# Six units of one channel group in the hand-over of h, and a new order of four engines for them

## The chip, the cores and the metric

One core of a Trainium2 chip runs the whole program in one launch. The metric is the device time of that launch in microseconds (us). Five engines work side by side, each through a list of instructions of its own and in that order: TensorE (PE in the profile, its weight loads are PEld), VectorE (DVE), ScalarE (ACT), GpSimd (POOL) and SyncE (SP, which issues the DMAs). They meet only at semaphores: an instruction waits until a counter has reached a value, and adds to a counter when it is done.

## The reference

Input x is 32 images of 96 channels by 32 x 32 pixels. First comes an attention block with a small convolutional MLP, then a block whose core is a convolutional non-negative factorisation, then a token MLP. Only the factorisation is touched. Cut to it:

```
wp = abs(w) / max(sum(abs(w)), eps)        # 96 x 16 x 3 x 3, 6 channel groups of 16
x  = x / max(x.sum(channels), eps)
h  = 1/96 everywhere
repeat 25 times:
    recon = conv3x3(h, wp transposed, groups=6)
    nu    = x / max(recon, eps)
    h     = h * conv3x3(nu, wp, groups=6)
    h     = h / max(h.sum(channels), eps)   # the sum runs over all six groups
```

## The kernel before

The attention stage comes first, then the factorisation (function `nnmf`), then the token MLP. In the factorisation an image is cut into 4 x 2 patches, and the 8 patches times 16 channels of one group fill the 128 partitions; two images are one chunk, and a tile is then one group of one chunk, 128 x 512 for h and 128 x 612 for x and nu (with a rim). Four pairs of chunks are worked off one after the other; the two chunks of a pair take turns, so that one does its matmuls while the sum of the other is formed. One **item** is one iteration of one chunk: 50 items to a pair, 200 in all. Three pairs run in a loop over one written-out body of 50 steps, the fourth is written out behind it.

For one item and group k these operations follow one another (the names are those of the functions and are used below; the number behind is the group):

- TensorE `recon_near` k and `recon_far` k (L397): the reconstruction into one of two PSUM buffers (k even, k odd), 24 matmuls each. `recon_near` k waits for `nu_low` k-2, the last reader of its buffer, and for h. Between near and far stands a drain of TensorE where the far half follows at once (last argument True); where other work lies between, a wait on a semaphore.
- VectorE `weigh` k (L330): x / recon is prepared in PSUM. ScalarE `logarithm` k and `nu_high` k (L241, L246): nu as exp of a negative logarithm, high half in 16 bits. VectorE `residual` k and `nu_low` k (L336, L341): the low half.
- TensorE `corr_near` p and `corr_far` p (L404): the correction for the two groups 2p and 2p+1, each in two parts of 12 matmuls; they need both groups' nu_low and free result buffers.
- VectorE `update` k (L353, in the first iteration of a pair L351): h times the correction.
- GpSimd `add` k (L203): the six groups' h is summed up; TensorE `sum_up` (L473, L475) sums over the channels; ScalarE `clamp_sum`, `log_sum`, `exp_sum` (L258, L263, L268) and VectorE `sum_back`, `refine_sum` (L358, L363) make the reciprocal.
- Then h is handed on in **units**: GpSimd `normalise` (L209) multiplies by the reciprocal, ScalarE `split` (L253) makes the 16-bit high half, GpSimd `low` (L220) the 16-bit rest, and the first `recon_near` of that unit, two items later, waits for its semaphore `h_lo`. Units were groups 0, 1, 2-3 and 4-5.

The order of each engine is written out by hand in a function `step` for each of them. There i0 is the item whose reconstruction runs, i1 the item before it, i2 the one before that; so i1's update, sum and hand-over lie among i0's reconstruction. A step is the time from one `recon_near` 0 to the next. At the end of a pair (`LAST`) `low` only sets new start values, SyncE loads the next x (L150) and stores h once all units are normalised (L165, L154).

Of the kernel before, what the change touches and what calls it, by code (L numbers as in the profile page):

```python
# [22 lines left out]
GROUPS, GC = 6, 16  # L23
# [14 lines left out]
def nnmf(nc, Wc, x_dram, h_dram):  # L38
# [10 lines left out]
    with ctx:  # L49
# [33 lines left out]
        h_stored = [sem(f"h_stored{u}") for u in (0, 1)]  # L83
        pe_go = sem("pe_go")
        pool_go = sem("pool_go")
        UNIT = (slice(0, 1), slice(1, 2), slice(2, 4), slice(4, 6))
        recon, weighed, logged, nu_hi, nu_back, nu_lo = map(sem, ("recon", "weighed", "logged", "nu_hi", "nu_back", "nu_lo"))
        recon_half, corr_half = map(sem, ("recon_half", "corr_half"))
        ratio, h_raw, summed, total, s_clamp, s_log, s_inv, s_back, s_refined = map(sem, ("ratio", "hraw", "summed", "total", "sclamp", "slog", "sinv", "s_back", "s_refined"))
# [87 lines left out]
        @block.gpsimd  # L177
        def _(pool):
            pool.memset(ident[:, :], 0.0).then_inc(mask_step, 1)
            pool.wait_ge(mask_step, 1)  # L180
            pool.affine_select(out=ident[:, :], in_=ident[:, :], compare_op=ALU.not_equal, fill=1.0, base=0,
                               pattern=[[-1, 128]], channel_multiplier=1).then_inc(id_done, 1)

            pool.memset(blk[:, :, :], 1.0 / H_SCALE).then_inc(mask_step, 1)
            pool.wait_ge(mask_step, 2)
            pool.affine_select(out=blk[:, :, :], in_=blk[:, :, :], compare_op=ALU.is_ge, fill=0.0, base=0,
                               pattern=[[-GC, 8], [0, GC]], channel_multiplier=1).then_inc(mask_step, 1)
            pool.wait_ge(mask_step, 3)
            pool.affine_select(out=blk[:, :, :], in_=blk[:, :, :], compare_op=ALU.is_ge, fill=0.0, base=GC - 1,
                               pattern=[[GC, 8], [0, GC]], channel_multiplier=-1).then_inc(blk_done, 1)  # L190

            def start_h(e, c, n):
                g = UNIT[n]
                e.memset(hh[c][:, g, :].bitcast(F32), hi)
                e.memset(hl[c][:, g, :].bitcast(F32), lo).then_inc(h_lo[n], 1)

            @only
            def add(e, it, g):
                c = chunk(it)
                need(e, h_raw, count(it, 6, g + 1))  # L200
                if g > 1:
                    need(e, summed, count(it, 4, g - 1))
                e.tensor_tensor(acc[c][:, :], (acc[c][:, :] if g > 1 else hf[c][:, 0, :]), hf[c][:, g, :], ALU.add).then_inc(summed, 1)  # L203

            @only
            def normalise(e, it, n):
                c, g = chunk(it), UNIT[n]
                need(e, s_refined, count(it, 1, 1))
                e.tensor_tensor(hf[c][:, g, :], hf[c][:, g, :], sr[c][:, :].unsqueeze(1).broadcast_to((128, g.stop - g.start, A_COLS)), ALU.mult).then_inc(h_norm[n], 1)  # L209

            @only
            def low(e, it, n):
                c, g = chunk(it), UNIT[n]
                if it[2] >= LAST:
                    need(e, recon, count(it, 6, g.stop))
                    e.sem_inc(pool_go, 1)
                    start_h(e, c, n)
                else:
                    need(e, h_hi[n], count(it, 1, 1, LAST))
                    e.tensor_tensor(hl[c][:, g, :], hf[c][:, g, :], hh[c][:, g, :], ALU.subtract).then_inc(h_lo[n], 1)  # L220

            def step(t, k, b):
                i0, i1, i2 = (back(t, k, b, lag) for lag in range(3))
                add(pool, i0, 1); low(pool, i1, 1); add(pool, i0, 2); low(pool, i1, 2); add(pool, i0, 3); add(pool, i0, 4)
                normalise(pool, i1, 3); low(pool, i1, 3); normalise(pool, i0, 1); normalise(pool, i0, 0); normalise(pool, i0, 2)
                low(pool, i0, 0)

            for c in (0, 1):
                for n in range(len(UNIT)):
                    start_h(pool, c, n)  # L230
            schedule(pool, step)

        @block.scalar
        def _(act):
            act.preload_act_table_set("natural_log_exp_and_others")
            act.wait_ge(zeroed, 2)

            @only
            def logarithm(e, it, k):
                need(e, weighed, count(it, 6, k + 1))  # L240
                e.activation(half(yy[k % RING][:, :]), Pv[k % 2], ACT.Ln).then_inc(logged, 1)  # L241

            @only
            def nu_high(e, it, k):
                need(e, logged, count(it, 6, k + 1))
                e.activation(flat_nu(nh, k), yy[k % RING][:, :], ACT.Exp, scale=-1.0).then_inc(nu_hi, 1)  # L246

            @only
            def split(e, it, n):
                if it[2] < LAST:  # L250
                    c, g = chunk(it), UNIT[n]
                    need(e, h_norm[n], count(it, 1, 1))
                    e.activation(hh[c][:, g, :], hf[c][:, g, :], ACT.Copy).then_inc(h_hi[n], 1)  # L253

            @only
            def clamp_sum(e, it):
                need(e, total, count(it, 1, 1))
                e.activation(sc[:, :], PS[:, :], ACT.Relu, bias=low_c[:, 0:1]).then_inc(s_clamp, 1)  # L258

            @only  # L260
            def log_sum(e, it):
                need(e, s_clamp, count(it, 1, 1))
                e.activation(sy[:, :], sc[:, :], ACT.Ln, bias=low_c[:, 1:2]).then_inc(s_log, 1)  # L263

            @only
            def exp_sum(e, it):
                need(e, s_log, count(it, 1, 1))
                e.activation(sy[:, :], sy[:, :], ACT.Exp, scale=-1.0).then_inc(s_inv, 1)  # L268

            def step(t, k, b):  # L270
                i0, i1, i2 = (back(t, k, b, lag) for lag in range(3))
                logarithm(act, i0, 0); nu_high(act, i0, 0); logarithm(act, i0, 1); nu_high(act, i0, 1); logarithm(act, i0, 2)
                nu_high(act, i0, 2); clamp_sum(act, i1); split(act, i2, 3); log_sum(act, i1); exp_sum(act, i1); logarithm(act, i0, 3)
                nu_high(act, i0, 3); logarithm(act, i0, 4); nu_high(act, i0, 4); split(act, i1, 0); logarithm(act, i0, 5)
                nu_high(act, i0, 5); split(act, i1, 1); split(act, i1, 2)
            schedule(act, step)

        @block.vector
        def _(dve):
# [58 lines left out]
            @only  # L338
            def nu_low(e, it, k):
                need(e, nu_back, count(it, 6, k + 1))  # L340
                e.scalar_tensor_tensor(half(flat_nu(nl, k)), Pv[k % 2], 1.0, half(flat_nu(nh, k)),  # L341
                                       ALU.subtract, ALU.mult, reverse0=True).then_inc(nu_lo, 1)
# [22 lines left out]
            def step(t, k, b):  # L365
                i0, i1, i2 = (back(t, k, b, lag) for lag in range(3))
                weigh(dve, i0, 0); update(dve, i1, 3); residual(dve, i0, 0); nu_low(dve, i0, 0); update(dve, i1, 4); weigh(dve, i0, 1)
                update(dve, i1, 5); weigh(dve, i0, 2); residual(dve, i0, 1); nu_low(dve, i0, 1); residual(dve, i0, 2); nu_low(dve, i0, 2)
                weigh(dve, i0, 3); sum_back(dve, i1); refine_sum(dve, i1); residual(dve, i0, 3); nu_low(dve, i0, 3); weigh(dve, i0, 4)
                update(dve, i0, 0); update(dve, i0, 1); weigh(dve, i0, 5); residual(dve, i0, 4); nu_low(dve, i0, 4); residual(dve, i0, 5)  # L370
                update(dve, i0, 2); nu_low(dve, i0, 5)
            schedule(dve, step)

        @block.tensor
        def _(pe):
# [100 lines left out]

            def step(t, k, b):
                i0, i1, i2 = (back(t, k, b, lag) for lag in range(3))
                recon_near(pe, i0, 0); recon_far(pe, i0, 0, True); corr_near(pe, i1, 2, 0); corr_near(pe, i1, 2, 1); recon_near(pe, i0, 1)
                corr_far(pe, i1, 2, 0, False); corr_far(pe, i1, 2, 1, False); recon_far(pe, i0, 1, False); recon_near(pe, i0, 2)  # L480
                recon_far(pe, i0, 2, True); sum_up(pe, i1); recon_near(pe, i0, 3); recon_far(pe, i0, 3, True); corr_near(pe, i0, 0, 0)
                corr_near(pe, i0, 0, 1); corr_far(pe, i0, 0, 0, True); recon_near(pe, i0, 4); corr_far(pe, i0, 0, 1, False)
                recon_far(pe, i0, 4, False); recon_near(pe, i0, 5); recon_far(pe, i0, 5, True); corr_near(pe, i0, 1, 0)
                corr_near(pe, i0, 1, 1); corr_far(pe, i0, 1, 0, True); corr_far(pe, i0, 1, 1, False)
            schedule(pe, step)

# [1088 lines left out]
```

## Time and profile before

| | us |
|---|---|
| median of three runs | 6859.09 (6857.15 to 6867.15) |
| the profiled execution | 6863.22 |
| its span | 6861.5 |
| busy TensorE, VectorE, ScalarE, GpSimd | 6285.6, 5498.5, 3813.5, 4758.8 |

Busy time is the union of an engine's instructions; register, semaphore and wait instructions are not in it. Matmuls are pipelined and their ends are modelled, so a busy TensorE need not be at its peak. Two instructions of VectorE, ScalarE or GpSimd that follow each other without a wait overlap in the rows by up to 0.1 us. In the timelines a row is one instruction or several equal ones that follow each other; the bracket tells how long the engine was idle before it and what ended that, where it was more than some 0.1 us.

### The profile page before, as it was taken

The page shows a single profiled execution, that of the slowest core. Times are in us where ns is not written, and L with a number is a line of the kernel's source. Part 1 is how long each engine was busy: PE and PEld are TensorE (multiplying, and loading weights), DVE is VectorE, ACT ScalarE, POOL GpSimd, SP SyncE. Part 2 cuts the span into 40 slices and gives each one's busy share as a digit, 9 for nine tenths or more (in the row PEclk, how much of TensorE's full clock was granted, in tenths as well). Part 3 has the DMA queues.
Part 4 walks back from the last instruction along what each step waited for, and adds up shares of the span by engine and source line. Part 5 has one row for each costly group of instructions (what it writes and reads, how often), then busy time and mean ns, then how long its engine had stood idle before and what let it go on. Part 6 is the DMA issues. An engine that isn't in the chain of part 4 may idle for free. (4 is left out here: it accounts for less than half of the span.)

```text
span 6861.5 us, 230479 instructions
## 1 busy us (share of the span) xinstructions
PE 6285.6 (92%) x97977; PEld 3597.3 (52%) x97977; DVE 5498.5 (80%) x8000; ACT 3813.5 (56%) x5690; POOL 4758.8 (69%) x3268
## 2 busy tenths in 40 slices
PE   7999999999959999999999998999999999996887
PEld 3444444444425556555555655556555656564333
DVE  5666666666658888888888888888888888886998
ACT  3444444444416666665666665666665666664776
POOL 2333333333318888888888887888888888886776
PEclk9999999999979999999999999999999999998999
DMA  0000000000010000000000001000001000001221
GB/s 15 20 25 19 19 24 19 23 19 24 17 41 3 3 3 3 3 19 27 3 3 3 3 3 44 3 3 3 3 3 43 3 3 3 3 3 50 68 70 55
DMA packets 92457, 120.14 MB, mean 18 GB/s; under 512 B 23696, under 2 KB 73136, under 8 KB 91568
## 3 DMA queue, kind: packets, MB, share of 16 engines
q1 hardware_dynamic: 91568, 106.87, 5.4%
q8 instruction: 730, 11.96, 0.7%
q14 instruction: 159, 1.30, 0.1%
HBM read 53.67 MB, written 52.79 MB: 16 GB/s over the span
## 5 line engine op out<-in xcount | busy, mean ns | idle before, releaser
L241 ACT ACTIVATE nn_yy<-nn_P 128x612 f32<-128x612 f32 x1200 | 817.0, 681 | 1658.4 <-DVE nn_P L330 1640.4
L397 PE MATMUL nn_P<-nn_hh,nn_w 64*64 64x256 f16 x38400 | 1533.9, 273 | 220.0 <-DVE nn_nl L341 109.5
L209 POOL TENSOR_TENSOR nn_hf<-nn_hf,nn_sr 128x512 f32<-128x512 f32 (+1 forms) x800 | 1439.8, 1821 | 155.2 <-DVE nn_sr L363 155.2
L220 POOL TENSOR_TENSOR nn_hl<-nn_hf,nn_hh 128x512 f16<-128x512 f32 (+1 forms) x768 | 1266.7, 1649 | 312.2 <-ACT nn_hh L253 303.3
L397 PEld LDWEIGHTS nn_P<-nn_hh,nn_w 64*64 64x64 f16 x38400 | 1018.4, 106 | 839.2 <-issue 671.5
L404 PE MATMUL nn_P<-nn_nh,nn_w 64*64 64x512 f16 x19200 | 1314.5, 379 | 79.4 <-DVE nn_nl L341 9.9
L1104 PE MATMUL at_PC<-at_xp,at_w1T 97*128 97x512 f16 x5184 | 1235.8, 383 | 0.3 <-POOL at_xp L762 0.3
L330 DVE SCALAR_TENSOR_TENSOR nn_P<-nn_P,nn_xs 128x612 f32<-128x612 f32 x1200 | 960.8, 801 | 236.1 <-PE nn_P L397 213.1
L336 DVE TENSOR_TENSOR nn_P<-nn_P,nn_nh 128x612 f32<-128x612 f32 x1200 | 960.3, 800 | 213.0 <-ACT nn_nh L246 206.1
L397 PE MATMUL nn_P<-nn_hl,nn_w 64*64 64x256 f16 x19200 | 992.1, 270 | 3.7 <-issue 3.6
L341 DVE SCALAR_TENSOR_TENSOR nn_nl<-nn_P,nn_nh 128x612 f16<-128x612 f32 x1200 | 952.2, 794 | 34.4
L246 ACT ACTIVATE nn_nh<-nn_yy 128x612 f16<-128x612 f32 x1200 | 856.1, 713 | 37.9
L1104 PEld LDWEIGHTS at_PC<-at_xp,at_w1T 97*128 97x128 f16 x5184 | 495.0, 97 | 658.3 <-issue 89.4
L404 PEld LDWEIGHTS nn_P<-nn_nh,nn_w 64*64 64x64 f16 x19200 | 550.8, 105 | 523.0 <-issue 326.7
L203 POOL TENSOR_TENSOR nn_acc<-nn_acc,nn_hf 128x512 f32<-128x512 f32 x600 | 764.3, 1274 | 78.8 <-DVE nn_hf L353 46.6
L353 DVE TENSOR_TENSOR nn_hf<-nn_P,nn_hf 128x512 f32<-128x512 f32 x1152 | 767.8, 680 | 6.2 <-PE nn_P L404 5.7
L404 PE MATMUL nn_P<-nn_nl,nn_w 64*64 64x512 f16 x9600 | 751.8, 375 | 0.5 <-issue 0.2
L253 ACT ACTIVATE nn_hh<-nn_hf 128x512 f16<-128x512 f32 (+1 forms) x768 | 618.1, 828 | 0.0
L397 PEld LDWEIGHTS nn_P<-nn_hl,nn_w 64*64 64x64 f16 x19200 | 597.1, 107 | 7.7 <-issue 7.0
L404 PEld LDWEIGHTS nn_P<-nn_nl,nn_w 64*64 64x64 f16 x9600 | 323.9, 106 | 186.5 <-issue 6.9
L743 POOL TENSOR_TENSOR at_hd<-at_hd 128x512 f16<-128x512 f32 x96 | 120.7, 1258 | 286.4 <-DVE at_hd L934 281.6
L203 POOL TENSOR_TENSOR nn_acc<-nn_hf 128x512 f32<-128x512 f32 x200 | 255.7, 1278 | 70.8 <-DVE nn_hf L351 67.5
(208 smaller groups left out, 7352.9 us busy)
## 6 DMA issues: line engine op xcount, KB each, us to landing
xn_scratch<-at_xb SPq DMA_DIRECT2D x128, 114.8 KB
nn_xs<-xn_scratch SPq DMA_DIRECT2D x48, 306.0 KB, 3.1
at_x<-in_x SPq DMA_DIRECT2D x32, 384.0 KB, 3.3
x_scratch<-at_x SPq DMA_DIRECT2D x64, 192.0 KB, 2.1
h_scratch<-nn_hf SPq DMA_DIRECT2D x48, 256.0 KB, 2.9
ml_xt<-x_scratch SPq DMA_DIRECT2D x32, 384.0 KB, 4.3
ml_ht<-h_scratch SPq DMA_DIRECT2D x128, 96.0 KB
out<-ml_ot SPq DMA_DIRECT2D x64, 192.0 KB, 2.1
```

The costliest lines, as they stand in the source:

```text
L203: e.tensor_tensor(acc[c][:, :], (acc[c][:, :] if g > 1 else hf[c][:, 0, :]), hf[c][:, g, :], ALU.add).then_inc(summed, 1)
L209: e.tensor_tensor(hf[c][:, g, :], hf[c][:, g, :], sr[c][:, :].unsqueeze(1).broadcast_to((128, g.stop - g.start, A_COLS)), ALU.mult).then_i ...
L220: e.tensor_tensor(hl[c][:, g, :], hf[c][:, g, :], hh[c][:, g, :], ALU.subtract).then_inc(h_lo[n], 1)
L241: e.activation(half(yy[k % RING][:, :]), Pv[k % 2], ACT.Ln).then_inc(logged, 1)
L246: e.activation(flat_nu(nh, k), yy[k % RING][:, :], ACT.Exp, scale=-1.0).then_inc(nu_hi, 1)
L330: e.scalar_tensor_tensor(Pv[k % 2], Pv[k % 2], EPS * H_SCALE * W_SCALE, half(xs[chunk(it)][:, k, :, :].rearrange("p i n -> p (i n)")), ALU ...
L336: e.tensor_tensor(Pv[k % 2], Pv[k % 2], half(flat_nu(nh, k)), ALU.mult).then_inc(nu_back, 1)
L341: e.scalar_tensor_tensor(half(flat_nu(nl, k)), Pv[k % 2], 1.0, half(flat_nu(nh, k)), ALU.subtract, ALU.mult, reverse0=True).then_inc(nu_lo, 1)
L353: e.tensor_tensor(hf[c][:, g, :], P2[:, g % 3, :], hf[c][:, g, :], ALU.mult).then_inc(h_raw, 1)
L397: return pe.matmul(out[:, 0:AC, rows_y] if near else out[:, 1:BC, rows_y], w1[rows, wp, a, 1 if near else 0, k, cols], (hh, hl)[dp][u][row ...
L404: return pe.matmul(P2[cols, g % 3, :], w2[rows, wp, a, 1 if near else 0, g, cols], src[:, :, 0:AC, :] if near else src[:, :, 1:BC, :], sta ...
L1104: mm = e.matmul(PC[u % 2][:, :], w1T[wp_][:, c, tap, :], xp[q][dp][:, 16 * h + dy:16 * h + dy + 16, dx:dx + HW], start=(tap, wp_, dp) == ( ...
```

## The change

The units become six, one for each group. `normalise`, `split` and `low` are then called six times an item on tiles of one group, and each `recon_near` waits for its own group's `h_lo`; SyncE waits for six `h_norm` before it stores. The lists of the four engines are written anew:

```
-        UNIT = (slice(0, 1), slice(1, 2), slice(2, 4), slice(4, 6))
+        UNIT = tuple(slice(g, g + 1) for g in range(GROUPS))
 gpsimd
-  add(i0,1); low(i1,1); add(i0,2); low(i1,2); add(i0,3); add(i0,4)
-  normalise(i1,3); low(i1,3); normalise(i0,1); normalise(i0,0); normalise(i0,2)
-  low(i0,0)
+  add(i0,1); low(i1,2); add(i0,2); normalise(i1,3); normalise(i1,5); add(i0,3)
+  add(i0,4); low(i1,3); normalise(i1,4); low(i1,4); low(i1,5); normalise(i0,1)
+  normalise(i0,0); normalise(i0,2); low(i0,1); low(i0,0)
 scalar
-  logarithm 0; nu_high 0; logarithm 1; nu_high 1; logarithm 2
-  nu_high 2; clamp_sum(i1); split(i2,3); log_sum(i1); exp_sum(i1); logarithm 3
-  nu_high 3; logarithm 4; nu_high 4; split(i1,0); logarithm 5
-  nu_high 5; split(i1,1); split(i1,2)
+  logarithm 0; nu_high 0; split(i2,3); logarithm 1; nu_high 1
+  split(i2,5); logarithm 2; nu_high 2; clamp_sum(i1); split(i2,4); log_sum(i1)
+  exp_sum(i1); logarithm 3; nu_high 3; split(i1,1); logarithm 4
+  nu_high 4; split(i1,0); logarithm 5; nu_high 5; split(i1,2)
 vector (only the end)
-  update(i0,2); nu_low(i0,5)
+  nu_low(i0,5); update(i0,2)
 tensor
-  recon_near 0; recon_far 0 drain; corr_near(i1,2) both parts; recon_near 1
-  corr_far(i1,2) both, no drain; recon_far 1 no drain; recon_near 2
-  recon_far 2 drain; sum_up(i1); recon_near 3; recon_far 3 drain; corr_near(i0,0,0)
-  corr_near(i0,0,1); corr_far(i0,0,0) drain; recon_near 4; corr_far(i0,0,1)
-  recon_far 4 no drain; recon_near 5; recon_far 5 drain; corr_near(i0,1,0)
+  recon_near 0; recon_far 0 drain; recon_near 1; corr_near(i1,2) both parts
+  corr_far(i1,2) both, drain; recon_far 1 no drain; recon_near 2
+  recon_far 2 drain; sum_up(i1); recon_near 3; recon_far 3 drain; corr_near(i0,0,0)
+  recon_near 4; corr_near(i0,0,1); recon_far 4 no drain; corr_far(i0,0,0) no drain
+  corr_far(i0,0,1); recon_near 5; recon_far 5 drain; corr_near(i0,1,0)
   corr_near(i0,1,1); corr_far(i0,1,0) drain; corr_far(i0,1,1)
```

(Arguments are shortened here: where no item is named it is i0. The function bodies are unchanged.)

## Rows read from the trace of the kernel before

**Rows 1.** The factorisation's stretch: length, busy us (instructions) by engine, TensorE clock, DMA.
```profile
2050.00:6300.00 4250.00, 3922.18 (x87044) 2522.33 (x87036) 3745.69 (x5192) 2589.30 (x3762) 3691.47 (x2424) 1.00 0.03 8
```

**Rows 2.** Line L473, whole run; durations in ns, first and last start.
```profile
L473 PE MATMUL nn_PS<-nn_acc,nn_blk x400: 592/697/889, 2069.4 to 6288.8; 128*128 128x512 f32 x134
```

**Rows 3.** TensorE in time order, two steps: start, length, line, operation, tiles.
```profile
4012.59 0.63 PE L397 MATMUL nn_P<-nn_hh,nn_w 64*64 64x256 f16 x16
...
4039.51 0.63 PE L397 MATMUL nn_P<-nn_hh,nn_w 64*64 64x256 f16 x16
...
4041.45 1.13 PE L473 MATMUL nn_PS<-nn_acc,nn_blk 128*128 128x512 f32 x2
4042.41 1.02 PE L475 MATMUL nn_PS<-nn_hf,nn_blk 128*128 128x512 f32 x2
4043.94 0.63 PE L397 MATMUL nn_P<-nn_hh,nn_w 64*64 64x256 f16 x16 [0.51 <-DVE nn_nl L341]
...
4047.86 0.61 PE L397 MATMUL nn_P<-nn_hh,nn_w 64*64 64x256 f16 x16
...
4049.16 0.62 PE L397 MATMUL nn_P<-nn_hh,nn_w 64*64 64x256 f16 x16
...
4049.88 0.63 PE L397 MATMUL nn_P<-nn_hh,nn_w 64*64 64x256 f16 x16
...
4050.85 0.63 PE L397 MATMUL nn_P<-nn_hh,nn_w 64*64 64x256 f16 x16
...
4051.54 1.06 PE L404 MATMUL nn_P<-nn_nh,nn_w 64*64 64x512 f16 x16
...
4053.16 1.06 PE L404 MATMUL nn_P<-nn_nh,nn_w 64*64 64x512 f16 x16
...
4054.53 0.63 PE L397 MATMUL nn_P<-nn_hh,nn_w 64*64 64x256 f16 x16
```

**Rows 4.** VectorE in time order, the second of these steps.
```profile
4038.57 0.80 DVE L341 SCALAR_TENSOR_TENSOR nn_nl<-nn_P,nn_nh 128x612 f16<-128x612 f32 x1
...
4043.00 0.80 DVE L341 SCALAR_TENSOR_TENSOR nn_nl<-nn_P,nn_nh 128x612 f16<-128x612 f32 x1
...
4045.80 0.80 DVE L330 SCALAR_TENSOR_TENSOR nn_P<-nn_P,nn_xs 128x612 f32<-128x612 f32 x1 [0.47 <-PE nn_P L397]
...
4048.94 0.80 DVE L341 SCALAR_TENSOR_TENSOR nn_nl<-nn_P,nn_nh 128x612 f16<-128x612 f32 x1
4050.05 0.80 DVE L330 SCALAR_TENSOR_TENSOR nn_P<-nn_P,nn_xs 128x612 f32<-128x612 f32 x1 [0.32 <-PE nn_P L397]
...
4051.96 0.79 DVE L330 SCALAR_TENSOR_TENSOR nn_P<-nn_P,nn_xs 128x612 f32<-128x612 f32 x1
...
4053.49 0.80 DVE L341 SCALAR_TENSOR_TENSOR nn_nl<-nn_P,nn_nh 128x612 f16<-128x612 f32 x1
```

**Rows 5.** Factorisation by line and shape: busy us, mean ns | idle before.
```profile
L209 POOL TENSOR_TENSOR nn_hf<-nn_hf,nn_sr 128x1024 f32<-128x1024 f32 x399 | 945.7, 2370 | 0.0
...
L220 POOL TENSOR_TENSOR nn_hl<-nn_hf,nn_hh 128x1024 f16<-128x1024 f32 x384 | 821.2, 2139 | 300.0 <-ACT nn_hh L253 300.0
...
L209 POOL TENSOR_TENSOR nn_hf<-nn_hf,nn_sr 128x512 f32<-128x512 f32 x400 | 500.1, 1271 | 155.2 <-DVE nn_sr L363 155.2
L220 POOL TENSOR_TENSOR nn_hl<-nn_hf,nn_hh 128x512 f16<-128x512 f32 x384 | 445.5, 1160 | 12.2 <-ACT nn_hh L253 3.4
L253 ACT ACTIVATE nn_hh<-nn_hf 128x1024 f16<-128x1024 f32 x384 | 400.5, 1043 | 0.0
...
L253 ACT ACTIVATE nn_hh<-nn_hf 128x512 f16<-128x512 f32 x384 | 235.6, 614 | 0.0
```

**Rows 6.** GpSimd in time order, the same step.
```profile
4038.71 2.68 POOL L203 TENSOR_TENSOR nn_acc<-nn_acc,nn_hf 128x512 f32<-128x512 f32 x2
...
4045.23 2.14 POOL L220 TENSOR_TENSOR nn_hl<-nn_hf,nn_hh 128x1024 f16<-128x1024 f32 x1 [1.53 <-ACT nn_hh L253]
4048.01 4.86 POOL L209 TENSOR_TENSOR nn_hf<-nn_hf,nn_sr 128x512 f32<-128x512 f32 x3 [0.63 <-DVE nn_sr L363]
```

More of the change, by code:

```diff
@@ L223, in step @@
                 i0, i1, i2 = (back(t, k, b, lag) for lag in range(3))
-                add(pool, i0, 1); low(pool, i1, 1); add(pool, i0, 2); low(pool, i1, 2); add(pool, i0, 3); add(pool, i0, 4)
-                normalise(pool, i1, 3); low(pool, i1, 3); normalise(pool, i0, 1); normalise(pool, i0, 0); normalise(pool, i0, 2)
-                low(pool, i0, 0)
+                add(pool, i0, 1); low(pool, i1, 2); add(pool, i0, 2); normalise(pool, i1, 3); normalise(pool, i1, 5); add(pool, i0, 3)
+                add(pool, i0, 4); low(pool, i1, 3); normalise(pool, i1, 4); low(pool, i1, 4); low(pool, i1, 5); normalise(pool, i0, 1)
+                normalise(pool, i0, 0); normalise(pool, i0, 2); low(pool, i0, 1); low(pool, i0, 0)
             for c in (0, 1):
@@ L271, in step @@
                 i0, i1, i2 = (back(t, k, b, lag) for lag in range(3))
[L272 to L275, printed above, removed]
+                logarithm(act, i0, 0); nu_high(act, i0, 0); split(act, i2, 3); logarithm(act, i0, 1); nu_high(act, i0, 1)
+                split(act, i2, 5); logarithm(act, i0, 2); nu_high(act, i0, 2); clamp_sum(act, i1); split(act, i2, 4); log_sum(act, i1)
+                exp_sum(act, i1); logarithm(act, i0, 3); nu_high(act, i0, 3); split(act, i1, 1); logarithm(act, i0, 4)
+                nu_high(act, i0, 4); split(act, i1, 0); logarithm(act, i0, 5); nu_high(act, i0, 5); split(act, i1, 2)
             schedule(act, step)
@@ L370, in step @@
                 update(dve, i0, 0); update(dve, i0, 1); weigh(dve, i0, 5); residual(dve, i0, 4); nu_low(dve, i0, 4); residual(dve, i0, 5)
-                update(dve, i0, 2); nu_low(dve, i0, 5)
+                nu_low(dve, i0, 5); update(dve, i0, 2)
             schedule(dve, step)
@@ L478, in step @@
                 i0, i1, i2 = (back(t, k, b, lag) for lag in range(3))
-                recon_near(pe, i0, 0); recon_far(pe, i0, 0, True); corr_near(pe, i1, 2, 0); corr_near(pe, i1, 2, 1); recon_near(pe, i0, 1)
-                corr_far(pe, i1, 2, 0, False); corr_far(pe, i1, 2, 1, False); recon_far(pe, i0, 1, False); recon_near(pe, i0, 2)
+                recon_near(pe, i0, 0); recon_far(pe, i0, 0, True); recon_near(pe, i0, 1); corr_near(pe, i1, 2, 0); corr_near(pe, i1, 2, 1)
+                corr_far(pe, i1, 2, 0, True); corr_far(pe, i1, 2, 1, False); recon_far(pe, i0, 1, False); recon_near(pe, i0, 2)
                 recon_far(pe, i0, 2, True); sum_up(pe, i1); recon_near(pe, i0, 3); recon_far(pe, i0, 3, True); corr_near(pe, i0, 0, 0)
-                corr_near(pe, i0, 0, 1); corr_far(pe, i0, 0, 0, True); recon_near(pe, i0, 4); corr_far(pe, i0, 0, 1, False)
-                recon_far(pe, i0, 4, False); recon_near(pe, i0, 5); recon_far(pe, i0, 5, True); corr_near(pe, i0, 1, 0)
+                recon_near(pe, i0, 4); corr_near(pe, i0, 0, 1); recon_far(pe, i0, 4, False); corr_far(pe, i0, 0, 0, False)
+                corr_far(pe, i0, 0, 1, False); recon_near(pe, i0, 5); recon_far(pe, i0, 5, True); corr_near(pe, i0, 1, 0)
                 corr_near(pe, i0, 1, 1); corr_far(pe, i0, 1, 0, True); corr_far(pe, i0, 1, 1, False)
```

## The prediction

> **What bounds the kernel now.** I read the busy table first, then the factorisation by itself, then one step of it engine by engine. Over the factorisation the reader is to see four engines that are all well filled and none that is full: in 4250 us TensorE is busy 3922, VectorE 3746, GpSimd 3691, ScalarE 2589, at the full clock [rows 1]. So no busy time sets the pace, a chain of hand-overs does. The 200 items' sums start between 2069.4 and 6288.8 us [rows 2], 199 steps of 21.20 us on average. Two ordinary steps that follow each other take (4054.53 - 4012.59) / 2 = 20.97 us [rows 3]. The difference, 0.23 us a step or 46 us in all, lies in disturbed steps and in the ends of the pairs.
>
> From here on a time such as 49.88 stands for 4049.88. Of the second step I want the chain from one recon_near 0 to the next. recon_near 3 starts at 43.94 after 0.51 us of idleness that nu_low 1 ended [rows 3]; nu_low 1 began at 43.00 and took 0.80 [rows 4], so the release took 0.14. recon_near 5 at 49.88 follows in the same way from nu_low 3 (48.94 + 0.80 + 0.14) [rows 3, 4]. Between them stand recon 3, weigh 3, logarithm, exponential, residual and nu_low 3, and ahead of them the like chains of groups 0 and 1. That is the two-buffer rule: a reconstruction needs the buffer that the group two before it held. From recon_near 5 on TensorE works nearly without a gap: recon_far 5 at 50.85, corr_near of pair 1 at 51.54, corr_far at 53.16, the next recon_near 0 at 54.53 [rows 3]. What the reader is not to see is a wait of TensorE for h: the hand-over of h, which the new units make finer, ends no wait on this chain. So any gain has to come from the new orders.
>
> **Part 1, the first half of a step (recon_near 1 put ahead of the correction of the item before; a drain in place of a wait).** Up to recon_near 3 the chain goes through nu_low 0 and nu_low 1, and VectorE's list there is unchanged. TensorE does the same matmuls in another order up to recon_far 1. I value this at nothing; what hides it is that recon_near 2 waits for nu_low 0 in any case (38.57 + 0.80 + 0.14 = 39.51) [rows 3, 4]. At the end of VectorE's list nu_low 5 and update 2 change places: the earlier one gains, the later one loses at most one instruction of 0.80 us [rows 4]. Their reader, the correction of groups 4 and 5, now stands behind a recon half of 0.65 us (below) and so has most of that to spare: nothing.
>
> **Part 2, the second half (recon 4 drawn ahead of most of the correction of groups 0 and 1).** From recon_near 4 at 47.86 to recon_far 4 at 49.16 TensorE issues one recon half and one part of a correction, 1.30 us, so 0.65 us each [rows 3]. From corr_near to corr_far with its drain pass 53.16 - 51.54 = 1.62 us, two parts and 0.32 for the drain. Before, recon_near 4 had the second part of corr_near, a drain and the first part of corr_far ahead of it; now it has none of them and can start 1.62 us earlier, near 46.24, and recon_far 4 near 47.54. weigh 4 no longer waits: its 0.32 us of idleness for TensorE [rows 4] goes. What is late next is weigh 5: it needs recon_far 5, which cannot move (nu_low 3), and by the distance of weigh 4 from recon_far 4 (50.05 - 49.16 = 0.89) it starts at 50.85 + 0.89 = 51.74 and not at 51.96 [rows 3, 4]. So 0.22 us is left of it, and nu_low 4 ends at 54.07 and not at 54.29. The next recon_near 0 waits for nu_low 4 and started 0.24 behind it; by that it could come at 54.31. But TensorE's own work ends later: corr_far at 53.16 plus two parts of 0.65 is 54.46. Before it was 54.53, so 0.07 us are gained. A little more comes from update 0, which is 0.3 earlier and which corr_near of pair 1 needs (51.54 is 0.69 behind recon_far 5, and a half takes 0.65). I take 0.08 us a step. The ends are 0, if something else holds recon_near 0, and 0.22, VectorE's whole gain.
>
> **Part 3, the finer units.** GpSimd: in each of two operations two double tiles become four single ones: normalise 4 x 1271 - 2 x 2370 = 344 ns more, low 4 x 1160 - 2 x 2139 = 362 ns [rows 5]. Together 0.70 us a step, beside 1.53 + 0.63 = 2.16 us of idleness [rows 6]: hidden, so long as the order leaves it there. ScalarE: 4 x 614 - 2 x 1043 = 0.37 us [rows 5] beside some 39% of idleness [rows 1]. The split of group 5 now stands between nu_high 1 and logarithm 2 and delays nu_low 2 by up to 0.61 us; behind nu_low 2 VectorE is idle for 0.47 us ahead of weigh 3 [rows 4]. So 0 to 0.14 us stay uncovered; I take 0, the nearer end, as ScalarE's instructions overlap by some 0.05 to 0.1 us where none waits, twice here. exp_sum gets that 0.61 from in front and 0.43 back, as the split behind clamp_sum is now a single tile. Without such cover each 0.1 us costs 199 x 0.1 = 20 us.
>
> **Part 4, the added waits.** recon_near 3 and recon_near 5 now wait for h_lo too, behind nu_low, on the chain itself. The trace has both prices: recon_near 2 has such a second wait and starts 0.14 us behind nu_low 0, as recon_near 3 and 5 do with one wait; recon_near 0 has it too and starts 0.24 behind nu_low 4 [rows 3, 4]. So 0 to 0.10 us each; I take 0, as TensorE's own work already accounts for 0.17 of recon_near 0's 0.24. The Trainium skill (Perfetto Trace Analysis, Identifying Dependency Chains) says that an instruction which waits for several engines may get extra EventSemaphore instructions put in front of it; recon_near 2 speaks against a price for it here, recon_near 0 does not exclude one. By that rule the result would be the third case below.
>
> **The ends of pairs.** There `low` only sets start values, and the store of h waits for the last unit; the last normalise comes later in the list but the cheap `low`s in front of it make up for that: nothing.
>
> **Sum.** 199 x 0.08 = 16 us; I take 15, since disturbed steps need not gain. The profiled execution took 6863.2 us (span 6861.5), so it would take 6848; the median of the runs is 4.1 lower, 6859.1, so 6844.
>
> **The rivals.** 0.2% of the time, about what a measurement of this kernel can tell from none, is 13.7 us: faster means below 6845.4, slower above 6872.8.
>
> *The gain is given back on GpSimd (no change, 6860).* Its list now puts normalise 3 and 5 ahead of the last two adds. Two adds take 2.68 us from the first's start [rows 6], and two normalises of 1.27 in place of one `low` of 2.14 [rows 5] put sum_up from 41.45 to about 41.9. It lasts until 42.41 + 1.02 = 43.43 [rows 3], then 43.9, and recon_near 3 is due at 43.94: hardly anything to spare. Then clamp_sum, split 4 (0.61), low 4 (1.16): h of group 4 arrives near 46.5, when recon_near 4 could have started at 46.24; TensorE is then ready for recon_near 5 at 46.6 + 5 x 0.65 = 49.85, due at 49.88. Two places with under 0.1 us to spare; late by 0.08 there, the gain is gone. For it: the narrow numbers. Against it: the estimates are the strict ones, and GpSimd's durations hardly vary.
>
> *The second waits cost their 0.10 (slower, 6881).* Place: recon_near 3 and 5, both on the chain. 2 x 0.10 - 0.08 = 0.12 us a step, 199 times, 22 us with all kept: 6859 + 22 = 6881. It decides from 0.04 each on, where it eats the gain; from about 0.075 each (2 x 0.075 - 0.08 = 0.07, times 199 is 14) the kernel is measurably slower. For it: recon_near 0. Against it: recon_near 2.
>
> *More than the typical step shows (faster, 6829).* recon_near 0's release is now 0.15 us ahead of TensorE's own work, so late releases there, part of the 46 us in disturbed steps, are hidden too: another third of them, 15 us.
>
> **How the numbers follow.** Forecast 45% (its own range 6836 to 6852, a little over half of it below 6845.4), given back on GpSimd 25% (6852 to 6873), second waits 15% (6870 to 6895), more gain 15% (6822 to 6836). Faster: 0.45 x 0.6 + 0.15 + a little = 0.43; slower: 0.15 and a little of the second case = 0.18; the rest 0.39. The range 6826 to 6884 leaves out about a tenth on each side or less.
>
> **What would show it.** Ordinary steps of 20.89 us; weigh 4 without idleness; recon_near 0 at 1.30 behind corr_far, not 1.37; recon_near 3 and 5 still 0.14 behind nu_low 1 and 3; sum_up some 0.45 us later in the step and recon_near 3 not released by it. It is wrong if recon_near 3, 4 or 5 are found waiting for h or for the sum, if the 0.14 has become 0.24, or if GpSimd has no idleness left in a step.

## The result, and the profile after

The changed kernel took 6894.7 us (median of 5 runs, 6890.2 to 6902.0) where the kernel before took 6864.9 beside it: a ratio of 1.0047, 95% interval 1.0032 to 1.0062. It is slower by about 30 us; forecast were 15 less. The profiled execution has a span of 6888.5 us against 6861.5.

First the same view as [rows 1], the factorisation's stretch (length, busy us and instructions by engine, TensorE's clock), and the line of [rows 2]:

```profile
2050.00:6300.00 4250.00, 3921.49 (x86840) 2507.78 (x86836) 3779.77 (x5176) 2659.89 (x4139) 3782.57 (x3208) 1.00 0.03 8
```
```profile
L473 PE MATMUL nn_PS<-nn_acc,nn_blk x400: 592/697/906, 2068.7 to 6315.9; 128*128 128x512 f32 x134
```

Both views end at 6300 us, so the end of the changed kernel's factorisation is not in its line. Up to there the clock is the same and TensorE is as busy; the last sum now starts at 6315.9 and not at 6288.8. All of the 27 us lies in the factorisation. ScalarE does more (2660 us against 2589), and so does GpSimd, as two lines by shape show against [rows 5] (1277 and 1163 ns for the single tiles, no double ones left):

```profile
L209 POOL TENSOR_TENSOR nn_hf<-nn_hf,nn_sr 128x512 f32<-128x512 f32 x1188 | 1490.4, 1277 | 153.6 <-DVE nn_sr L363 153.6
L220 POOL TENSOR_TENSOR nn_hl<-nn_hf,nn_hh 128x512 f16<-128x512 f32 x1152 | 1323.1, 1163 | 216.4 <-ACT nn_hh L253 216.0
```

Next an undisturbed step, TensorE in time order, the answer to [rows 3]; recon_near 0 is at 5500.03 and again at 5520.88:

```profile
5500.03 0.62 PE L397 MATMUL nn_P<-nn_hh,nn_w 64*64 64x256 f16 x16
...
5501.65 0.61 PE L397 MATMUL nn_P<-nn_hh,nn_w 64*64 64x256 f16 x16
...
5502.31 1.04 PE L404 MATMUL nn_P<-nn_nh,nn_w 64*64 64x512 f16 x16
...
5505.23 0.62 PE L397 MATMUL nn_P<-nn_hh,nn_w 64*64 64x256 f16 x16
...
5505.95 0.63 PE L397 MATMUL nn_P<-nn_hh,nn_w 64*64 64x256 f16 x16
...
5508.39 1.12 PE L473 MATMUL nn_PS<-nn_acc,nn_blk 128*128 128x512 f32 x2 [0.63 <-POOL nn_acc L203]
5509.35 1.02 PE L475 MATMUL nn_PS<-nn_hf,nn_blk 128*128 128x512 f32 x2
5510.38 0.63 PE L397 MATMUL nn_P<-nn_hh,nn_w 64*64 64x256 f16 x16
...
5512.96 0.63 PE L397 MATMUL nn_P<-nn_hh,nn_w 64*64 64x256 f16 x16
...
5516.32 0.63 PE L397 MATMUL nn_P<-nn_hh,nn_w 64*64 64x256 f16 x16
...
5519.56 1.10 PE L404 MATMUL nn_P<-nn_nh,nn_w 64*64 64x512 f16 x16
...
5520.88 0.65 PE L397 MATMUL nn_P<-nn_hh,nn_w 64*64 64x256 f16 x16
```

VectorE in the same step (compare [rows 4]): nu_low 0, nu_low 1, nu_low 3, weigh 4, nu_low 4. And GpSimd (compare [rows 6]): the last two adds, and low 4 and 5.

```profile
5505.01 0.80 DVE L341 SCALAR_TENSOR_TENSOR nn_nl<-nn_P,nn_nh 128x612 f16<-128x612 f32 x1
...
5509.44 0.80 DVE L341 SCALAR_TENSOR_TENSOR nn_nl<-nn_P,nn_nh 128x612 f16<-128x612 f32 x1
...
5515.38 0.80 DVE L341 SCALAR_TENSOR_TENSOR nn_nl<-nn_P,nn_nh 128x612 f16<-128x612 f32 x1
5516.09 0.79 DVE L330 SCALAR_TENSOR_TENSOR nn_P<-nn_P,nn_xs 128x612 f32<-128x612 f32 x1
...
5519.72 0.79 DVE L341 SCALAR_TENSOR_TENSOR nn_nl<-nn_P,nn_nh 128x612 f16<-128x612 f32 x1
```
```profile
5505.64 2.70 POOL L203 TENSOR_TENSOR nn_acc<-nn_acc,nn_hf 128x512 f32<-128x512 f32 x2
...
5511.69 2.29 POOL L220 TENSOR_TENSOR nn_hl<-nn_hf,nn_hh 128x512 f16<-128x512 f32 x2 [1.01 <-ACT nn_hh L253]
```

This step takes 20.85 us, a little less than forecast. So an undisturbed step does not explain the loss. I took the starts of all recon_near 0, 2, 3 and 5 in the trace and summed the distances over 198 steps. Half of the steps before were under 21.09 us, now 21.18; a quarter were over 21.21, now over 21.50; steps under 21.0 were 73, now 39. The fastest twentieth is unchanged (20.89, now 20.88). The sums, in us, with those of the experiments that follow:

| kernel | near 0 to 2 | 2 to 3 | 3 to 5 | 5 to next 0 | all |
|---|---|---|---|---|---|
| before | 1194.9 | 878.4 | 1181.0 | 944.3 | 4198.6 |
| after | 1215.9 | 880.3 | 1190.2 | 938.8 | 4225.3 |
| e1: after, first half old | 1192.2 | 882.7 | 1196.9 | 945.2 | 4216.9 |
| s2: after, second half old | 1229.8 | 889.7 | 1181.5 | 943.8 | 4244.9 |
| s3: after, both halves old | 1196.7 | 884.3 | 1180.8 | 939.6 | 4201.3 |
| e4: before, six units | 1194.8 | 882.2 | 1191.8 | 938.7 | 4207.5 |
| s1: after, cuts shifted | 1208.4 | 882.5 | 1199.6 | 937.6 | 4228.2 |
| g1: after, no add 4 | 1217.9 | 880.8 | 1192.6 | 933.0 | 4224.3 |
| s4: after, no drain | 1205.0 | 941.2 | 1192.5 | 942.5 | 4281.1 |
| s5: s4, weigh 1 first | 1201.4 | 896.8 | 1185.2 | 931.3 | 4214.8 |

Of the 26.7 us, 21.0 are in the first half of the step and 9.2 between recon_near 3 and 5; 5.5 come back behind recon_near 5. What stands there? TensorE's waits over the factorisation (what waited for what: us, times, longest), before and then after:

```profile
PE nn_P L397 <- DVE nn_nl L341: 104.5, 198, 2.5
PE nn_P L397 <- issue: 15.3, 22, 4.6
...
PE nn_PS L473 <- POOL nn_acc L203: 9.4, 29, 2.1
PE nn_P L404 <- issue: 5.5, 13, 0.9
```
```profile
PE nn_PS L473 <- POOL nn_acc L203: 77.3, 155, 1.5
PE nn_P L397 <- DVE nn_nl L341: 43.8, 118, 0.9
PE nn_P L397 <- issue: 27.2, 53, 4.4
PE nn_P L404 <- issue: 19.8, 48, 0.9
```

Two things changed. TensorE now waits ahead of sum_up for GpSimd where it used to wait behind it for nu_low 1: 121.1 us for both together against 113.9, little new time. And "issue", which means that no event in the trace explains the idleness, grew by 26.2 us, in about three times as many places. One such place, TensorE in time order, a step that begins at 2337.31 and takes 22.09 us; the last row is corr_near of pair 2:

```profile
2338.95 0.61 PE L397 MATMUL nn_P<-nn_hh,nn_w 64*64 64x256 f16 x16
2339.39 0.39 PE L397 MATMUL nn_P<-nn_hl,nn_w 64*64 64x256 f16 x8
2340.66 1.06 PE L404 MATMUL nn_P<-nn_nh,nn_w 64*64 64x512 f16 x16 [0.87 <-issue]
```

VectorE's last result that corr_near waits for is update 2, done at 2338.41 + 0.68 = 2339.09, ahead of the end of recon_near 1:

```profile
2338.41 0.68 DVE L353 TENSOR_TENSOR nn_hf<-nn_P,nn_hf 128x512 f32<-128x512 f32 x1
```

TensorE's weight loads stop too, and they wait for no other engine. The DMA view of 2338 to 2342 us, 40 slices of 0.1, shows one transfer, at 2338.4, on the queue that fetches TensorE's instructions:

```profile
2339.28 0.23 PEld L397 LDWEIGHTS nn_P<-nn_hl,nn_w 64*64 64x64 f16 x8
2340.65 0.58 PEld L404 LDWEIGHTS nn_P<-nn_nh,nn_w 64*64 64x64 f16 x16 [1.14 <-issue]
```
```profile
GB/s 0 0 0 0 164 0 0 0 0 0 0 0 0 0 0 0 0 0 0 0 0 0 0 0 0 0 0 0 0 0 0 0 0 0 0 0 0 0 0 0
```

Over the factorisation this queue has:

```profile
q8 instruction: 704, 11.53, 1.1%
```

11.53 MB in 704 packets is 16.4 KB each. A step has 899 TensorE instructions (436 matmuls, 436 weight loads, 27 waits, drains and the like), and 200 times 899 over 704 is 255: one packet for every 256 instructions, 3.5 a step and 3 instructions over. So the cuts between packets stand half a packet further in each next step, and for a while the same stall comes back in every second one: in the even steps 8 to 16 of the loop's three turns of 50 steps the first half takes 6.62 us on average, in the odd steps 7 to 15 6.00.

That gives the theory (S): TensorE runs out of instructions. A recon half issues 48 in 0.65 us, one of the two parts of a correction half 24 in the same time. The new first half has three recon halves in a row, 144 instructions in some 2 us, and behind them no wait any more in which the next packet could arrive. The rivals: the finer units cost time on GpSimd (G), or the new order waits for another engine (W).

### The profile page after: what moved, and what is told of

Read it like the earlier page. It is cut to its first block and busy times, and to the rows that moved or that the text cites. A ratio compares the mean times of both kernels' runs of the same rounds, so it can differ in the third digit from the quotient of the medians.

```text
span 6888.5 us, 231711 instructions
## 1 busy us (share of the span) xinstructions
PE 6300.9 (91%) x97977; PEld 3590.7 (52%) x97977; DVE 5540.7 (80%) x8000; ACT 3891.2 (56%) x6074; POOL 4867.0 (71%) x4092
## 5 line engine op out<-in xcount | busy, mean ns | idle before, releaser
L209 POOL TENSOR_TENSOR nn_hf<-nn_hf,nn_sr 128x512 f32<-128x512 f32 x1200 | 1505.3, 1277 | 158.4 <-DVE nn_sr L363 158.4
L220 POOL TENSOR_TENSOR nn_hl<-nn_hf,nn_hh 128x512 f16<-128x512 f32 x1152 | 1323.1, 1163 | 216.4 <-ACT nn_hh L253 216.0
L253 ACT ACTIVATE nn_hh<-nn_hf 128x512 f16<-128x512 f32 x1152 | 714.2, 620 | 321.0 <-POOL nn_hf L209 320.2
L404 PEld LDWEIGHTS nn_P<-nn_nh,nn_w 64*64 64x64 f16 x19200 | 566.9, 106 | 478.9 <-issue 289.1
```

What stands on the lines that cost most here:

```text
L404: return pe.matmul(P2[cols, g % 3, :], w2[rows, wp, a, 1 if near else 0, g, cols], src[:, :, 0:AC, :] if near else src[:, :, 1:BC, :], sta ...
```

## The experiments

All were timed in 5 rounds beside the kernel before; its median was 6868.6 us for e1 to e4, 6864.1 for s1 to s4 and 6866.6 for the last two.

**e1: the changed kernel with TensorE's first half in the old order.**

```
-  near 0; far 0 drain; near 1; corr_near(i1,2); corr_far(i1,2) drain; far 1
+  near 0; far 0 drain; corr_near(i1,2); near 1; corr_far(i1,2) no drain; far 1
```

> The changed kernel, but TensorE's first half of a step (up to recon_far 1) in the old order, with the wait on a semaphore instead of the drain. Theory S (instruction supply): the loss sits in the stretch from recon_near 0 to recon_near 2, where the two traces differ by 21 us in sum (1215.9 against 1194.9), and comes from three recon halves in a row, which use up instructions faster than they are brought in; this kernel then gains about 20 us on the changed one, near 6875 where before is 6865. Theory G (GpSimd): the later sum_up and the late h of group 4 are the loss; then this kernel stays at the changed one's time, within 5 us.

6887.4 us, ratio 1.0026 (1.0017 to 1.0035), between what S (6875) and G (the changed kernel's time) expected. The first half went back to 1192.2 us, all of its 23.7. But 15.5 came back elsewhere (2.4 at sum_up, 6.7 and 6.4 behind it). The place was right; that removing it brings all of it back was not.

**e2: the kernel before with the new first half**, VectorE's new end and, for it, split 1 and low 1 earlier.

```
-  near 0; far 0 drain; corr_near(i1,2); near 1; corr_far(i1,2) no drain; far 1     (tensor)
+  near 0; far 0 drain; near 1; corr_near(i1,2); corr_far(i1,2) drain; far 1
-  add(i0,1); low(i1,1); add(i0,2); ...; normalise(i0,2); low(i0,0)                (gpsimd)
+  add(i0,1); add(i0,2); ...; normalise(i0,2); low(i0,1); low(i0,0)
```

> The kernel before (four units) with only the new first half: recon_near 1 ahead of the correction, the drain, nu_low 5 ahead of update 2, and split 1 and low 1 earlier so that recon_near 1 has its h. Theory S: 15 to 25 us slower than before, in the stretch from recon_near 0 to recon_near 2. Theory G: no change, within 5 us.

6997.2 us, 1.0187 (1.0173 to 1.0201). The first half took 1213.2 (before 1194.9), as in the changed kernel. But the rest of the loss is my own edit's: low 1 ahead of low 0 behind a double normalise makes h of group 0 late, and behind recon_near 5 1069.3 us stand in place of 944.3. The wait, a line that neither kernel has:

```profile
PE nn_P L397 <- POOL nn_hl L220: 87.1, 160, 0.8
```

**e3: the kernel before with TensorE's new second half alone.**

```
-  corr_near(0) 2nd; corr_far(0) 1st drain; near 4; corr_far(0) 2nd; far 4; near 5
+  near 4; corr_near(0) 2nd; far 4; corr_far(0) no drain, both; near 5
```

> The kernel before with only TensorE's new second half (recon 4 ahead of most of the correction of groups 0 and 1). By the forecast's own sum: 15 us faster than before, ordinary steps of 20.89 us. By what the changed trace shows from recon_near 5 to the next recon_near 0 (938.8 against 944.3 us in sum): about 5 us faster. If the second half itself loses: slower than before by 5 us or more.

7033.3 us, 1.0240 (1.0226 to 1.0254). From recon_near 3 to 5 it took 1350.2 us in place of 1181.0: recon_near 4, drawn ahead, stands until the double low of groups 4 and 5 is done (in one step that ends at 4034.99, and recon_near 4 starts at 4035.09). Only the finer units make the new second half possible; valuing it by itself was a mistake in method.

**e4: the kernel before with six units**, the pairs done one after the other in the old places.

```
-  UNIT = (slice(0, 1), slice(1, 2), slice(2, 4), slice(4, 6))
+  UNIT = tuple(slice(g, g + 1) for g in range(GROUPS))
```

> The kernel before with six units and nothing else: each double normalise, split and low is two single ones that follow each other at the old place. Theory S and the forecast: hidden, within 5 us of before. Theory G: the 0.70 us a step more on GpSimd shows, 5 to 20 us slower.

6878.6 us, 1.0013 (1.0004 to 1.0022): 10 us slower, which is G's range in time. The place is another, though: two splits behind clamp_sum hold up exp_sum and logarithm 3 on ScalarE (recon_near 3 to 5: 1191.8). The changed kernel's order has one split there.

**s1: the same kernel with the cuts elsewhere.**

```
+            for _ in range(128):
+                pe.sem_inc(pe_go, 1)
             schedule(pe, step)
```

> The changed kernel with 128 further instructions (semaphore increments that nobody waits for) on TensorE ahead of the factorisation's loop, where the trace shows it waiting some 57 us anyway. Nothing in a step is touched; only the places at which TensorE's instruction stream is cut into its pieces of 256 (16384 bytes, each a packet of the instruction queue) move by half a piece. A step has 899 TensorE instructions, 3.5 pieces and 3, so the pieces of one step are then those of its neighbour before. Theory S (TensorE stands still for want of instructions): the stalls change places. In the changed kernel the first half of a step (recon_near 0 to recon_near 2) takes 6.62 us on average in the even steps 8 to 16, 58 to 66 and 108 to 116, and 6.00 in the odd steps 7 to 17 between them; here the even ones have about 6.0 and the odd ones about 6.6. The time stays at 6894 within 10 us, since each step has one of the two cuts either way. Theory W (a wait of the new order itself, on another engine's result): the same even steps have 6.6 as before, and the time is 6894 within 4.

The stalls changed places: the even steps now have 5.95 us, the odd ones 6.54 (6.62 and 6.00 before the shift). In this kernel the step at 2357.39, the fourteenth like the one at 2337.31 above, runs through, and the fifteenth stops:

```profile
2359.47 0.39 PE L397 MATMUL nn_P<-nn_hl,nn_w 64*64 64x256 f16 x8
2359.69 1.04 PE L404 MATMUL nn_P<-nn_nh,nn_w 64*64 64x512 f16 x16
...
2381.04 0.39 PE L397 MATMUL nn_P<-nn_hl,nn_w 64*64 64x256 f16 x7
2382.13 0.29 PE L397 MATMUL nn_P<-nn_hl,nn_w 64*64 64x256 f16 x1 [0.69 <-issue]
```

It stops between the seventh and the eighth of eight like matmuls, where the program has no wait at all. Theory W cannot do that.

The traces show it over the whole loop. Take as a stall every distance between the starts of two neighbouring matmuls that is over 0.25 us longer than the lower quartile at the same place of the step, leave out the stretch around sum_up, where TensorE waits for GpSimd, and count the instructions from the loop's start, 899 a step. Over the loop's 150 steps, 130 of the changed kernel's 149 stalls then fall into the same sixteenth of the packet, 66 us in all. In s1 it is 130 of 153, 72 us, in the sixteenth half a packet further on. In the kernel before it is 40 of 49, 23 us, in the same sixteenth as in the changed kernel: the stalls were there already, and the new order made three times as many of them.

The time was 6914.0 us, 1.0072 (1.0059 to 1.0086), 19 more than expected of both theories, since I had taken the 128 instructions as free. They are not, as they run behind the 57 us wait and not in it. The first reconstruction, ahead of the loop, had waited 3.08 us at 2035.91 in the changed kernel; here it stands

```profile
2056.97 1.07 PE L397 MATMUL nn_P<-nn_hh,nn_w 64*64 64x256 f16 x16 [22.94 <-issue]
```

Within the loop the sum is 4228.2 against 4225.3: shifted, not larger, as S says.

**s2 and s3: the changed kernel with TensorE's second half old, and with both halves old.**

```
-  near 4; corr_near(0) 2nd; far 4; corr_far(0) no drain, both; near 5
+  corr_near(0) 2nd; corr_far(0) 1st drain; near 4; corr_far(0) 2nd; far 4; near 5
```

> The changed kernel with the second half of TensorE's step (from corr_near 0 on) in the order of the kernel before; the first half stays new, the units and the other three engines stay as changed. The changed kernel lost 9.2 us of its trace between recon_near 3 and recon_near 5 and won 5.5 between recon_near 5 and the next recon_near 0. Theory S: the halves drawn ahead of a dense row are what stalls; the first stretch goes back to 1181 to 1186 us over 198 steps (from 1190), the loss of 21 us in the first half of the step stays (1216), and the time is 6885 to 6895. Theory G (the finer units as such cost: more runs on GpSimd and ScalarE): the stretch between recon_near 3 and 5 stays at 1190 as with the units alone (1192), and the time stays at 6895 to 6900, since the gain of 5.5 goes as well.

> The changed kernel with TensorE's whole order of the kernel before: six units and the new orders of ScalarE, VectorE and GpSimd alone. Theory S: all that the change lost comes from TensorE's two new halves; the stretch recon_near 0 to 2 has 1193 to 1197 us (1195 before), recon_near 3 to 5 has 1181 to 1186, and what is left is the small gain of 5 behind recon_near 5: 6855 to 6870, the kernel before or a little under. Theory G (units): 1190 between recon_near 3 and 5 and about 2 us more from sum_up on GpSimd: 6872 to 6882, as the units alone had (6878.6, 1.0013 of before).

s2: 6910.7 us, 1.0069 (1.0056 to 1.0083); s3: 6871.6 us, 1.0010 (1.0001 to 1.0020). With both halves old the loss is nearly gone: the units and the other three engines' orders cost 0.1%, TensorE's new order the rest. s3's time lies between the two expectations (up to 6870, from 6872); its stretch from recon_near 3 to 5, 1180.8 where G expected 1190, decides for S. With six units in the changed kernel's orders that stretch is 1181 where the second half is old (s2, s3) and 1185 to 1200 where it is new. s2's time missed: its first half got worse, not better (1229.8 against 1215.9).

Counted as above (900 instructions a step in e1, 898 in s2), the stalls at that place in the packet follow TensorE's order: 39 of 19 us with both halves old (s3), 76 of 51 us with the new first half (s2), 92 of 50 us with the new second half (e1). The sum of "issue" is a poorer measure: s3 has 52.7 us of it, most of it in 151 short waits ahead of corr_near 2. In the steps from 4010 us on they end 0.1 us behind update 2, now the last of VectorE's list (4017.15 + 0.68, corr_near 2 at 4017.93), so there they are waits for it.

**s4 and s5: no drain in the first half.** s4 puts recon_far 1 between corr_near 2 and corr_far 2, so that TensorE has 0.4 us to spare ahead of recon_near 2. s5 also has weigh 1 ahead of update 4 on VectorE.

```
-  corr_far(i1,2) drain; far 1; near 2        (tensor, s4 and s5)
+  far 1; corr_far(i1,2) no drain; near 2
-  update(i1,4); weigh 1                      (vector, s5)
+  weigh 1; update(i1,4)
```

> The changed kernel with recon_far 1 put ahead of corr_far 2, so that a half of other work stands between corr_near 2 and corr_far 2 and the drain between them (0.30 us of TensorE) becomes a wait for a half long done. TensorE then comes to recon_near 2 at 5.5 us of the step instead of 5.9, where nu_low 0 on VectorE lets it go at 5.9 only: 0.4 us of slack in the first half. Theory S: the supply stalls of the first half (43 us over 198 steps above the shortest 5.92) fall into this slack up to 0.4 each; recon_near 0 to 2 drops from 1216 to 1190 to 1198 us, and the time to 6870 to 6880, unless update 4, whose corr_far 2 now ends 0.3 us later, is late and gives 0.1 us a step (20 us) back on VectorE: then 6885 to 6900. Theory W (the loss is a wait on VectorE's or GpSimd's results): no gain, 6893 to 6915.

> The order without the drain in the first half again, and on VectorE weigh 1 ahead of update 4 (with recon_far 1 drawn ahead, weigh 1's input is there 1.0 us before corr_far 2 ends). Without this swap the stretch from recon_near 2 to 3 had grown from 880 to 941 us: update 4 waited for corr_far 2 until 6.03 us of the step instead of 5.71, and weigh 1 and all of nu_low 1's chain were queued behind it. If that was the cause, the stretch falls to 885 to 905 (nu_low 1 no later than in the changed kernel, sum_up some 0.5 us later, since update 4 now follows weigh 1), and the time from 6944 to 6885 to 6905. If it was TensorE's supply or another wait, it stays above 925 and the time above 6925. The first half (recon_near 0 to 2) stays at 1200 to 1210 by theory S.

s4: 6944.5 us, 1.0115 (1.0099 to 1.0130), outside every expectation. The first half gave back 10.9 us and not 18 to 26, and from recon_near 2 to 3 61 were lost: corr_far 2 ends later, update 4 waits for it, and weigh 1 with the whole chain of nu_low 1 is queued behind. VectorE's wait of update for corr_far, in s4 (20.0 us, 40 times in the changed kernel):

```profile
DVE nn_hf L353 <- PE nn_P L404: 64.7, 111, 1.6
```

s5: 6883.1 us, 1.0024 (1.0015 to 1.0034). The swap took 44 of the 61 back; the other 16 are sum_up, which now starts at 8.56 us of the step and takes 1.91 until recon_near 3. The slack does soak up stalls: counted as above (900 a step), 72 of 43 us stand in s5's first half, more than the changed kernel's 52 of 31 us, and yet the stretch is 14.5 us shorter (1201.4). s5 and e1, whose intervals overlap, are the best kernels with TensorE's new second half, but not better than the kernel before.

**g1: the changed kernel without GpSimd's add 4** (group 4 is left out of the sum).

```
-  add(i0,3); add(i0,4); low(i1,3)
+  add(i0,3); low(i1,3)
```

> The changed kernel without GpSimd's add 4: group 4 is left out of the normalising sum, so GpSimd has one run of 1.27 us less in each step and sum_up's first product goes after add 3, some 1.3 us earlier. Theory G (the change's loss sits on GpSimd and at sum_up, which starts at 8.4 us of the step instead of 7.9): the stretch from recon_near 2 to recon_near 3 falls below that of the kernel before, to 860 to 875 us over 198 steps (880 in the changed kernel, 878 in the kernel before), and the time goes to 6865 or under. Theory S (TensorE's instruction supply): recon_near 3 waits for nu_low 1 in both kernels, the stretch from recon_near 2 to 3 falls by 0 to 6 us and the other three, 1216, 1190 and 939, stay within 8 each: 6885 to 6897.

6888.9 us, 1.0028 (1.0018 to 1.0038), as S says. TensorE's wait for the sum is gone and the one for nu_low 1 is back in its place:

```profile
PE nn_P L397 <- DVE nn_nl L341: 138.1, 230, 1.0
...
PE nn_PS L473 <- POOL nn_acc L203: 0.5, 1, 0.5
```

recon_near 2 to 3 stays at 880.8 us. GpSimd is not what the change lost by.

No version that computes the whole beat the kernel before; s3 comes nearest.

## Why the prediction was wrong

**The failed step is Part 1**, "I value this at nothing; what hides it is that recon_near 2 waits for nu_low 0 in any case". The half cost 21.0 us (1215.9 against 1194.9); s2 and s3, which differ in it alone, have 1229.8 and 1196.7. In an undisturbed step the sentence holds: the shortest first halves take 5.92 us in both kernels (here 5505.95 - 5500.03, 0.14 behind nu_low 0). But the cover is thin. recon_far 1 leaves 0.07 us until recon_near 2 (0.72 for a half of 0.65), and TensorE's row ahead of it grew denser just when its wait ahead of corr_near 2 went. Before, corr_near 2 came 0.99 us behind recon_far 0, a half and 0.34 of waiting:

```profile
4034.51 0.66 PE L397 MATMUL nn_P<-nn_hh,nn_w 64*64 64x256 f16 x16
...
4035.50 1.06 PE L404 MATMUL nn_P<-nn_nh,nn_w 64*64 64x512 f16 x16
```

Now it comes 0.66 behind recon_near 1, with no wait (5502.31 - 5501.65). A stall then goes straight into the step: 44 of the 198 first halves are over 0.3 us longer than 5.94, the median of both kernels, by 33 us in all; before they were 11, by 13. Two of them, 7 us, are in either kernel the first steps of the loop's second and third turn. I had counted TensorE's matmuls and not the instructions that carry them, and the sentence that disturbed steps "need not gain" left out that they can lose.

**Part 2, right in mechanism, lost in the sum.** weigh 4 has no idleness now (5516.09 follows at once), recon_near 0 stands 1.32 behind corr_far (forecast 1.30, before 1.37), and recon_near 5 0.14 behind nu_low 3. The median of the distance from corr_far to recon_near 0 went from 1.37 to 1.32, 0.055 us a step. Over 198 steps 5.5 us were left behind recon_near 5, not 16, and recon_near 3 to 5, held to be fixed by nu_low 3, took 9.2 more. s1 and s2 put these to the same cause and to the new second half. For the size, e1 and s3 differ in this half alone: 1196.9 against 1180.8 between recon_near 3 and 5, with 31 stalls at the place in the packet against 3, and no gain behind recon_near 5 (945.2 against 939.6).

**Part 3** nearly held: the finer units cost 0.1% with their orders (s3), and 5.9 us of that between recon_near 2 and 3. sum_up came 0.48 us later in the step (medians 7.88 and 8.36), forecast 0.45.

**Part 4** held: recon_near 3 and 5 start 0.14 us behind nu_low 1 and 3 (5510.38 and 5516.32), so the second wait has no price here. The Trainium skill (Perfetto Trace Analysis, Identifying Dependency Chains) says that extra EventSemaphore instructions may stand ahead of such a wait; the trace shows no time for them here.

**The rival on GpSimd** foresaw both of its places: sum_up ends as recon_near 3 starts (5509.35 + 1.02), and recon_near 4 waits for low 4, 2.58 us behind recon_near 3 instead of 2.30. The second of these the prediction had named as a sign of being wrong. Both are hidden: g1 shows it for the first, and weigh 4 without idleness for the second.

**What stays open.** The two halves don't add: the new first half costs 0.6% with the old second one (s2 against s3) and 0.2% with the new one (after against e1). In the sums over the steps the new second half loses 15.6 us with the old first one (e1 against s3) and gains 19.6 with the new one (after against s2). That each order puts other waits beside the cuts, and that what is absorbed at one comes out at another, is how I read it; no run separates that further, and why one boundary stalls and another does not is not shown.

## What to carry to other kernels

Where an engine runs many small instructions, count instructions per microsecond, not only busy time: a wait that looks idle can be what lets the next packet of instructions arrive, and an order that closes it can, as here, gain a little in the clean steps and lose more in the others. To tell such a stall from a wait, shift the program by half a packet and see whether it moves, or count the stalls by their place in the packet. And look at more than two neighbouring steps before a step is called ordinary.

## What was not expected of the hardware

In the step shown, weight loads went on at 2340.65, 2.2 us after the fetch began at 2338.4. The Trainium skill (Runtime: NRT & Kernel Launch, Instruction fetch mechanics) says that instructions come in blocks of 16 KiB, 256 instructions, the next one fetched while the present one runs, and that the cost of a boundary is mostly hidden. The runs agree on the block (704 packets of 16.4 KB). "Mostly hidden" fits the kernel before, with 40 stalls over 0.25 us at the loop's some 527 boundaries, better than the changed one, with 130.

A semaphore increment that nobody waits for took TensorE 0.155 us: (22.94 - 3.08) / 128 in s1. Padding a program with them is not free.
